# A graph layer's edge stage: an eight-group ring for gathered rows, unrolled gathers, and a split normalisation before the second gather stage

## What was changed

The ring of gathered Q rows holds 8 groups. The third group is gathered in the block before, behind the scatter of K. The remaining gathers and VectorE's groups are written out without a loop, and the gathers take their row numbers where they lie, so ScalarE's copies go. The first group's edge attributes are loaded ahead of K. In the block before the second layer's gathers, the inverse roots are found in two parts (tiles 0 to 14 and 15 to 24), ScalarE makes the stored rows straight from `x_sb` for four of the five tile groups, and VectorE makes the last; the normalised rows themselves are made in the next block. The mask that carries a running sum on is copied into PSUM and read from there.

```diff
-AHEAD = 2
+AHEAD = 3
+GQ = 8
-        qr = sb_high(qr_ctx, "qr", [E, GI, G, D])
+        qr = sb_high(qr_ctx, "qr", [E, GQ, G, D])
# the block before, GpSimd
-                for g in range(AHEAD):
-                    for u in range(G): ...
+                for g in range(AHEAD - 1):
+                    gather(g)
                 pool.wait_ge(s_pos, 1)
                 for t in range(T):
...
+                gather(AHEAD - 1)
                 pool.wait_ge(s_kst, 16 * T)
# edge stage, sync
-                sp.dma_start(loc[:, 0, :], ...)
-                load_k(sp, 0)
-                sp.wait_ge(s_eaz, 1)
+                sp.dma_start(loc[:, 0, :], ...)
+                sp.wait_ge(s_eaz, 1)
+                load_ea(0, 0, True)
+                load_k(sp, 0)
+                sp.wait_ge(s_eaz, 2)
+                load_locals(0, 0)
# edge stage, GpSimd
-                    pool.wait_ge(s_staged, n + g - AHEAD + 1)
-                    pool.sem_inc(s_open, 1)
-                            in_offset=bass.IndirectOffsetOnAxis(ap=src_s[:, g, u:u + 1], axis=0)).then_inc(s_got[g], 16)
-                for g in range(AHEAD, GI):
-                    gather(0, g)
-                with pool.Fori(1, EITER) as i:
-                    for g in range(GI):
-                        gather(i * GI, g)
+                for n in range(AHEAD, NK):
+                    if n >= GQ:
+                        pool.wait_ge(s_free, n - GQ + 1)
+                    for u in range(G):
+                        nc.gpsimd.indirect_dma_start(out=qr[:, n % GQ, u, :], out_offset=None, in_=q_rows,
+                                                     in_offset=bass.IndirectOffsetOnAxis(ap=src_t[:, n, u:u + 1], axis=0))\
+                          .then_inc(s_got[n % GQ], 16)
# edge stage, ScalarE
-                        act.wait_ge(s_free, i * GI + g + AHEAD + 1)
-                        act.sem_inc(carrier, 1)
-                        stage(bass.ds(i * GI + g + AHEAD, 1), (g + AHEAD) % GI)
# edge stage, VectorE
-                with v.Fori(0, EITER) as i:
-                    for g in range(GI):
+                for n in range(NK):
+                    g, row, at = n % GI, qr[:, n % GQ], slice(n * G, (n + 1) * G)
# before the second layer's gathers, VectorE
+                for part in PARTS6:                       # slice(0, 3), slice(3, NG)
+                    for i in range(part.start, part.stop):
+                        add_outputs(i)
+                    tiles = slice(part.start * G, part.stop * G)
+                    link(nc.vector.tensor_scalar(sq6[:, tiles], mv6[:, tiles, 1], LN_EPS, None, ALU.add))
+                    inverse_root(v, inv_dev6[:, tiles], sq6[:, tiles], root_t[:, tiles])
+                    link(nc.vector.tensor_tensor(scale6[:, tiles], inv_dev6[:, tiles], rsq_deg[:, tiles], ALU.mult))
+                    nc.vector.scalar_tensor_tensor(shift6[:, tiles], mv6[:, tiles, 0], -1.0, scale6[:, tiles], ALU.mult, ALU.mult)\
+                      .then_inc(s_mv6, 1)
+                for t in range((NG - 1) * G, T):
+                    last = nc.vector.tensor_scalar(yt[:, t, :], x_sb[:, t, :], mv6[:, t, 0:1], scale6[:, t:t + 1],
+                                                   ALU.subtract, ALU.mult)
# ScalarE
-                        last = nc.scalar.activation(yt[:, t, :], n_sb[:, t, :], ACT.Copy, scale=rsq_deg[:, t:t + 1])
+                        last = nc.scalar.activation(yt[:, t, :], x_sb[:, t, :], ACT.Identity, bias=shift6[:, t:t + 1],
+                                                    scale=scale6[:, t:t + 1])
# the second layer's gather stage, VectorE
+                for t in range(T):
+                    nc.vector.tensor_scalar(n_sb[:, t, :], x_sb[:, t, :], mv6[:, t, 0:1], inv_dev6[:, t:t + 1],
+                                            ALU.subtract, ALU.mult)
+                dve_order.link(v, nc.vector.tensor_copy(goes_on[:, 0:J], same[:]))
-                            sums(n, u), prev, same[:, n * G + u:n * G + u + 1], fr[:, n % GI, u, :], ALU.mult, ALU.add))
+                            sums(n, u), prev, goes_on[:, n * G + u:n * G + u + 1], fr[:, n % GI, u, :], ALU.mult, ALU.add))
```

More of the change, by code:

```diff
@@ L227, in sem1 @@
             return sems1[-1]
-        s_got = [sem(f"rows{g}_gathered") for g in range(GI)]
+        s_got = [sem(f"rows{g}_gathered") for g in range(GQ)]
         qr_ctx = ExitStack()
-        qr = sb_high(qr_ctx, "qr", [E, GI, G, D])
+        qr = sb_high(qr_ctx, "qr", [E, GQ, G, D])
         with ExitStack() as st:
@@ L366, in _, with gather @@
                 pool.wait_ge(s_qst, 32 * NG)
-                for g in range(AHEAD):
+                def gather(g):
                     for u in range(G):
@@ L663, in build @@
         s_webd, s_ea = sem1("we_loaded"), [sem1(f"ea{g}_loaded") for g in range(GI)]
-        s_staged, s_open = sem1("indices_staged"), sem1("gathers_open")
         s_loc = [sem1(f"locals{g}_loaded") for g in range(GI)]
@@ L674, in build @@
             we2 = sb(st, "we2", [2 * ED, 2 * H])
-            src_s = sb(st, "src_s", [E, GI, G], I32)
             kp = sb(st, "kp", [3 * R, KB, D], BF16)
@@ L717, in _ @@
             def _(sp):
-                sp.dma_start(loc[:, 0, :], locals_[0:G * E].partition_broadcast(3 * R)).then_inc(s_loc[0], 16)
-                load_k(sp, 0)
-                sp.wait_ge(s_eaz, 1)
                 def load_ea(i, g, tail):
@@ L740, in _ @@
                 last_i, last_g = REST // G // GI, REST // G % GI
-                with sp.Fori(0, last_i) as i:
+                sp.dma_start(loc[:, 0, :], locals_[0:G * E].partition_broadcast(3 * R)).then_inc(s_loc[0], 16)
+                sp.wait_ge(s_eaz, 1)
[3 more added lines that the diff above has]
+                load_locals(0, 0)
+                for g in range(1, GI):
+                    load_ea(0, g, True)
+                    load_locals(0, g)
+                with sp.Fori(1, last_i) as i:
                     for g in range(GI):
@@ L762, in _ @@
             def _(pool):
-                def gather(n, g):
-                    pool.wait_ge(s_staged, n + g - AHEAD + 1)
-                    pool.sem_inc(s_open, 1)
+                for n in range(AHEAD, NK):
+                    if n >= GQ:
+                        pool.wait_ge(s_free, n - GQ + 1)
                     for u in range(G):
-                        nc.gpsimd.indirect_dma_start(
-                            out=qr[:, g, u, :], out_offset=None, in_=q_rows,
-                            in_offset=bass.IndirectOffsetOnAxis(ap=src_s[:, g, u:u + 1], axis=0)).then_inc(s_got[g], 16)
-                for g in range(AHEAD, GI):
-                    gather(0, g)
-                with pool.Fori(1, EITER) as i:
-                    for g in range(GI):
-                        gather(i * GI, g)
+                        nc.gpsimd.indirect_dma_start(out=qr[:, n % GQ, u, :], out_offset=None, in_=q_rows,
+                                                     in_offset=bass.IndirectOffsetOnAxis(ap=src_t[:, n, u:u + 1], axis=0))\
+                          .then_inc(s_got[n % GQ], 16)
                 for s in sems0:
@@ L787, in _ @@
                 act.sem_inc(s_esk, GI)
-                def stage(at, g):
-                    nc.scalar.activation(src_s[:, g, :], src_t[:, at, :].rearrange("p a u -> p (a u)"), ACT.Copy)\
-                      .then_inc(s_staged, 1)
                 def k_onehots(slot, k_slot, turn):
@@ L838, in _ @@
             def _(pe):
-                pe.wait_ge(s_cntz, 1)
-                pe.wait_ge(s_webd, 32)
-                nc.tensor.matmul(psC[0:P, 0:T], zb[:], zb[:, 0:T], start=True, stop=False, skip_group_check=True)
                 pe.sem_inc(s_ead, GI)
                 pe.sem_inc(s_ohu, GI)
+                pe.wait_ge(s_cntz, 1)
+                nc.tensor.matmul(psC[0:P, 0:T], zb[:], zb[:, 0:T], start=True, stop=False, skip_group_check=True)
+                pe.wait_ge(s_webd, 32)
                 with pe.Fori(0, EITER) as i:
@@ L886, in _ @@
                                  skip_group_check=True).then_inc(s_cnt, 1)
-                pe.wait_ge(s_free, GI + NK)
+                pe.wait_ge(s_free, NK)
                 for h in range(H):
@@ L903, in k_onehots @@
                     last.then_inc(s_kt, 1)
-                v.sem_inc(s_free, GI)
-                nc.vector.memset(ea[:], 0.0).then_inc(s_eaz, 1)
                 nc.vector.memset(we2[:], 0.0).then_inc(s_webz, 1)
+                nc.vector.memset(ea[:, 0, :], 0.0).then_inc(s_eaz, 1)
                 nc.vector.memset(zb[:], 0.0).then_inc(s_cntz, 1)
+                nc.vector.memset(ea[:, 1:GI, :], 0.0).then_inc(s_eaz, 1)
                 for n in range(2):
@@ new lines, in _ @@
+                for n in range(NK):
+                    g, row, at = n % GI, qr[:, n % GQ], slice(n * G, (n + 1) * G)
+                    k_onehots((n + 1) % GI, K_SLOT[(n + 1) % GI], (n + 1) // GI)
+                    v.wait_ge(s_ohu, n + 1)
```

(53 more changed lines are left out.)

## The computation

```python
# first graph layer, on n = layernorm(x)
Q, K, V = n @ Wq, n @ Wk, n @ Wv
score = (Q[src] * K[tgt]).reshape(E, 8, 32).sum(-1) * 32 ** -0.5 + edge_attr @ We
attn  = segment_softmax(score, tgt)              # max and sum over the edges of a target
x     = x + (segment_sum(attn * V[tgt], tgt) @ Wo + bo)
x     = x + expert_layer_0(layernorm(x))
# second graph layer, on n = layernorm(x)
t1    = n @ W1
msg   = (t1[src] + (n[src] * n[dst]) @ W2) / (sqrt(out_deg[src]) * sqrt(out_deg[dst]))
x     = x + normalise(leaky_relu(where(in_cnt > 0, t1 + segment_sum(msg, dst), 0) + b))
x     = x + expert_layer_1(layernorm(x))
```

## Where the time went without the edit

| what | value |
|---|---|
| time, median of 3 runs | 2508.56 us (2501.33 to 2509.01) |
| the profiled execution's own time | 2509.94 us |
| its span in the trace | 2507.8 us |
| busy share: PE, DVE, ACT, POOL | 59%, 44%, 34%, 43% |
| gathers of the edge stage (L768), 410 of them | 396.4 us busy, 967 ns each |
| gathers of the second layer (L1793), 420 of them | 397.2 us busy, 946 ns each |
| DMA busy and granted TensorE clock in the third of 40 slices (125 to 188 us) | 8 and 6 tenths |

### Profiler output for the unedited kernel

One profiled execution on the slowest core, in us unless ns is written; L12 is line 12 of the kernel. 1 busy time (PEld: TensorE's weight loads), 2 busy tenths in 40 slices (PEclk: granted clock), 3 DMA queues, 4 the chain that ended last, 5 costly groups with the idle time before them and its releaser, 6 DMA issues. The chain is left out here.

```text
span 2507.8 us, 34526 instructions
## 1 busy us (share of the span) xinstructions
PE 1479.6 (59%) x9103; PEld 1248.8 (50%) x9104; DVE 1110.5 (44%) x2671; ACT 860.2 (34%) x1831; POOL 1072.1 (43%) x1126
## 2 busy tenths in 40 slices
PE   5528888888854885999800000000047649999992
PEld 4426666666643564899700000000036549999992
DVE  6438677777756333111153333333346751111113
ACT  4326555556521442343311111111111214343430
POOL 1627777777703000222227777777750012222220
PEclk9869787778776887999955555555569569999996
DMA  4385555555451100655446666666630149999996
GB/s 114 107 165 160 154 156 152 155 154 153 136 114 51 31 20 4 198 195 196 161 128 210 210 210 209 209 210 215 205 119 0 52 149 340 330 344 338 334 345 200
DMA packets 264213, 434.49 MB, mean 173 GB/s; under 512 B 36520, under 2 KB 203959, under 8 KB 264039
## 3 DMA queue, kind: packets, MB, share of 16 engines
q1 hardware_dynamic: 203011, 289.15, 35.5%
q0 software_dynamic: 54768, 141.45, 19.2%
q10 hardware_dynamic: 6388, 3.39, 0.8%
HBM read 342.48 MB, written 91.37 MB: 173 GB/s over the span
## 5 line engine op out<-in xcount | busy, mean ns | idle before, releaser
L1793 POOL DMA_INDIRECT fr<-f_rows,src_i x420 | 397.2, 946 | 181.6 <-issue 127.0
L768 POOL DMA_INDIRECT qr<-q_rows,src_s x410 | 396.4, 967 | 164.0 <-issue 117.6
L2074 PE MATMUL psO<-acc,carry_on 128*125 128x256 f32 x50 | 22.4, 631 | 607.0 <-DVEq L1970 592.2
L1806 DVE SCALAR_TENSOR_TENSOR psA<-psA,same,fr 128x256 f32<-128x256 f32 x420 | 206.8, 492 | 323.9 <-DMA fr<-f_rows,src_i 302.7
L867 PE MATMUL psK<-kp,oh_k 126*128 x1680 | 294.9, 337 | 70.0 <-DVE qr L937 68.7
L2074 PEld LDWEIGHTS psO<-acc,carry_on 128*125 128x125 f32 x50 | 15.6, 325 | 613.5 <-DVEq L1970 592.5
L867 PEld LDWEIGHTS psK<-kp,oh_k 126*128 126x128 bf16 x1680 | 195.1, 116 | 165.1 <-issue 87.2
L1819 ACT ACTIVATE acc<-psA 128x1280 f32<-128x1280 f32 x84 | 103.9, 1237 | 433.8 <-DVEq L1809 432.7
L1600 ACT ACTIVATE m1hT<-m1psH,m1par 128x128 f32<-128x128 f32 x448 | 128.1, 368 | 252.1 <-PE m1psH L1620 252.1
L1620 PEld LDWEIGHTS m1psH<-m1xT,m1w 128*128 128x128 f32 x1792 | 211.3, 194 | 2.8
L1620 PE MATMUL m1psH<-m1xT,m1w 128*128 128x128 f32 x1792 | 211.5, 277 | 0.0
(11 more groups left out here) (448 smaller groups left out, 2406.6 us busy)
## 6 DMA issues: line engine op xcount, KB each, us to landing
m1w<-in_L_ffn_W_dram SPq DMA_DIRECT2D x112, 1024.0 KB, 7.1
run_rows<-acc SPq DMA_DIRECT2D x84, 640.0 KB, 3.7
m0w<-in_L_ffn_Wd_dram SPq DMA_DIRECT2D x32, 1024.0 KB, 5.1
loc<-locals_ SPq DMA_DIRECT2D x85, 157.5 KB
ea<-in_edge_attr_dram SPq DMA_DIRECT2D x84, 140.0 KB
yt<-y SPq DMA_DIRECT2D x15, 560.0 KB
m1b<-in_L_ffn_b_dram SPq DMA_DIRECT2D x56, 128.0 KB, 8.9
fr<-f_rows,src_i POOLq DMA_INDIRECT x420, 2.9
```

Source lines behind the costliest of these rows:

```text
L768: nc.gpsimd.indirect_dma_start(out=qr[:, g, u, :], out_offset=None, in_=q_rows, in_offset=bass.IndirectOffsetOnAxis(ap=src_s[:, g, u:u + 1 ...
L1793: nc.gpsimd.indirect_dma_start(out=fr[:, n % GI, u, :], out_offset=None, in_=f_rows, in_offset=bass.IndirectOffsetOnAxis(ap=src_i[:, n * G ...
L1806: dve_order.link(v, nc.vector.scalar_tensor_tensor(sums(n, u), prev, same[:, n * G + u:n * G + u + 1], fr[:, n % GI, u, :], ALU.mult, ALU. ...
```

## Measured

Run time went down by 0.88%.

The changed kernel takes 2485.41 us (median of 5 runs, 2480.68 to 2489.71) against 2506.79 us before (5 runs): a ratio of 0.9912, 95% interval 0.9892 to 0.9933. That is 21.4 us less, about half of the 41 us that were forecast, and outside the range. The profiled execution took 2480.68 us, its span 2478.9 us; it is the fastest of its five, so the pair of traces (29 us apart) shows more than the medians do.

What follows compares the result with a forecast made beforehand. GpSimd's issue of gathers was taken to bound both gather stages. About 35 us from the edge stage's earlier start and some 6 us from the roots, 41 us saved, gave 2467 us, range 2456 to 2483.

Steps and rivals of the forecast that it cites:

- the 41 us that were forecast: Whole kernel: about 35 us saved in the edge stage and some 6 us before the second layer's gathers.
- some 35 us were forecast: Edge stage: last gather 38 us sooner, less GpSimd's wait of some 2 us and perhaps 5 more.
- the late start and its cause: Edge stage: GpSimd idles until 167.72 us, row-number copies queued behind 23.70 us of issuing K's loads; gathers would begin about 136.5.
- the roots: Block before the second gathers: only the last two tile groups come late, plus about 3 us of roots; rows some 6 us sooner.
- The normalised rows and the mask in PSUM: Second layer's gather stage: GpSimd paces it, so the moved normalised rows and the mask in PSUM cost nothing.
- the price of the full ring: Edge stage: first slot free at 170.4 us, sixth group due at 168; GpSimd waits some 2 us, perhaps 5 more.
- The sentence that a deeper ring buys nothing: Edge stage: five gathers take 6.36 us, consumers can take the next group after 5.38, so a deeper ring buys nothing.
- slow code: Edge stage, written-out GpSimd and VectorE streams: 7.0 us a group, 52 us against 41 saved, 2520 us; slower had chance 0.02.

## Afterwards

### Why the time fell by half of what was forecast

**What made it faster, and why it fell short.** GpSimd's gathers bound the edge stage before and after: they come 1.27 to 1.28 us apart in every kernel here, five to a group, 84 groups. Nothing made them faster. The change let them start at 135.8 us instead of 167.7, because they no longer wait for copies of row numbers that stood in ScalarE's queue behind the issue of K's loads, and the ring of 8 groups let 25 of them run, besides the 15 issued a block earlier, before the first slot was needed again. The stage's last reduce starts at 669.5 us instead of 693.3, 23.8 us sooner, where some 35 us were forecast: GpSimd stood 13.2 us before a full ring, because the early gathers slowed the loads of K for which the consumers wait. Splitting the inverse roots gave 6.0 us more, as forecast: 36.0 us instead of 42.0 from the first add to the first gather of the second layer.

**Right: the late start and its cause.** The forecast had gathers begin at about 136.5 us; they began at 135.8. It had five fewer of them left in the stage, and there were 405 instead of 410.

**Right: the roots.** Six us were forecast. The traces show 6.0, and the kernel before with this half alone took 2500.4 us, ratio 0.996 (0.9944 to 0.9976). The normalised rows and the mask in PSUM cost nothing there, as forecast: a sum took 498 ns instead of 493, and the 420 gathers took 524.3 us from first to last start instead of 523.9.

**Wrong: the price of the full ring.** This is the step that failed. The forecast took the first slot to come free at 170.4 us, as in the kernel before, and granted GpSimd "some 2 us, and perhaps 5 more" of waiting for it; its sum for the edge stage, 38 us less the wait, "about 35 us", held 3 us. It named the reason for the 5, gathers that compete with K's loads, and mis-sized it. The first slot came free at 175.84 us and the wait was 13.2 us, 10.8 of it beyond the 0.3 us that lie between gathers anyway: 9.26 us at the first reuse, 2.07 us at the next. With a ring of 11 groups the wait was gone, the gathers took 517.7 us instead of 528.1 from first to last, and the kernel took 2470.11 us, ratio 0.985 against 0.9912. With a ring of 4 the wait was 32.7 us and the ratio 0.9958. The sentence that a deeper ring buys nothing was right of the steady pace and missed where the ring counts: it sets how many gathers run before the consumers start.

**Underneath: what the gathers do to K.** The slot came late because K did, and K came late because the gathers that had been brought forward took their share of the core's 16 DMA engines. Busy time of the stretch in which K is loaded, in three kernels (PE, PEld, DVE, ACT and POOL busy us with counts, then granted clock, DMA share, GB/s). First the kernel before, which gathers nothing there:

```profile
142.60:164.60 22.00, 0.93 (x4) 0.78 (x5) 0.00 (x0) 1.35 (x1) 0.00 (x0) 0.50 1.07 162
```

Then the changed kernel:

```profile
142.60:169.40 26.80, 0.00 (x0) 0.00 (x0) 0.00 (x0) 0.58 (x1) 18.45 (x20) 0.50 1.04 228
```

Then the changed kernel with its gathers held until K had come:

```profile
145.60:163.50 17.90, 0.02 (x1) 0.02 (x1) 0.00 (x0) 0.50 (x1) 0.10 (x1) 0.50 1.04 173
```

The DMA share is full in all three, and with the gathers more bytes have to pass. From the block's first load to K's first product it is 34.3 us with the gathers and 25.4 us with them held: 8.9 us. In the kernel before it is 29.4 us, so that the net delay of the first product is 4.8 us. There the edge attributes were loaded behind K and landed last; TensorE took their product just ahead of K's:

```profile
163.92 0.90 PE L855 MATMUL psE<-ident,ea 128*128 128x128 f32 x3 [15.97 <-DMA ea<-in_edge_attr_dram]
```

That loading them first saves the 4 us between 29.4 and 25.4 fits this, but the order of the loads was not tried by itself. The Trainium skill's page "DMA: Bandwidth & Descriptors", section "Issuing engines are not separate DMA queues", states that transfers started by different engines run on the same 16 DMA engines and interleave; the 8.9 us agree. The forecast had read that DMA was 8 tenths busy in a slice of 63 us of the profile; over the stretch itself it was full.

The edge stage's account, from the line of its gathers: 135.8 + 404 intervals of 1.2805 us + 10.8 us of waiting = 663.9 us for the last start. The forecast's terms, 136.5 + 404 intervals of 1.27 us + 3 us of waiting, put that start at 652.6 us. Of the 11.3 us between them the wait is 7.8 and the longer interval 4.2, less 0.7 for the earlier start. A gather took 976 ns in the mean instead of 967; it was 977 ns with the ring of 11, and 969 ns with the ring of 4 and with the gathers held. Why it grows when gathers run further ahead was not tried.

**The rest of the gap is not in the changed stretches.** Of the 41 us forecast these give 23.8 + 6.0 = 29.8 us in the traces; the two measurements of the changed kernel, by their medians, 21.4 and 24.6 us. Two things outside them show in the traces.

The first is the last block, which the change does not touch: it loads the second expert layer's outputs and adds them. From the last scatter of these outputs to the end of the kernel it takes 46.9 us in the kernel before and 48.6 us in it with the split roots alone, but 49.8 to 51.5 us in all six traces of kernels with the changed edge stage, some 3 us more. The issue of the loads there, first the kernel before, then the changed one:

```profile
2472.93 18.96 SPq L2119 DMA_DIRECT2D yt<-y  x20
```

```profile
2439.50 21.99 SPq L2134 DMA_DIRECT2D yt<-y  x20
```

Why these loads are slower was not tried.

The second is TensorE's clock in products that the change does not touch. The stretch of the 320 first products of the first expert layer's gate, the same columns: first the kernel before, then the changed one in both of its traces, then the changed one with a ring of 11.

```profile
816.30:963.90 147.60, 130.99 (x578) 91.11 (x578) 41.65 (x127) 64.72 (x143) 0.00 (x0) 0.90 0.07 21
```

```profile
792.40:936.90 144.50, 127.89 (x578) 88.94 (x578) 41.62 (x127) 64.67 (x143) 0.00 (x0) 0.92 0.07 21
```

```profile
797.70:935.90 138.20, 121.48 (x578) 84.76 (x578) 41.65 (x128) 64.70 (x144) 0.00 (x0) 0.96 0.08 22
```

```profile
785.60:920.30 134.70, 118.09 (x578) 82.81 (x578) 41.68 (x127) 64.65 (x143) 0.00 (x0) 0.99 0.08 23
```

The same work takes 134.7 to 147.6 us as the mean granted clock goes from 0.99 to 0.90 of its full speed, that is, from nearly all of it at the upper of the clock's two levels (2.4 GHz) to a mix with the lower (1.2 GHz); and one and the same kernel took 144.5 and 138.2 us. How far medians move with it was not measured; single runs of the changed kernel lie between 2478.37 and 2489.71 us. Whether the slower last block and the clock account for all of the remaining 5 to 8 us stays open: the edge part without the roots measured a ratio of 0.9931 (0.9909 to 0.9952), 17 us by that ratio, where its trace shows the stage's end 24.6 us sooner.

**Not seen: slow code.** The strongest way to be slower was that written-out streams would make a group take 7.0 us. Without the waits a group took 6.40 us, against 6.36 before.

### What to carry to other kernels

When a stream of gathers is brought forward, look at what else moves data in the stretch that it moves into: if the DMA share there is full, the earlier gathers delay whatever the consumers wait for first, and the ring must hold what comes in until those have started. Size such a ring by that time over the time of a group, plus the groups gathered beforehand, not by the steady pace: here 34 us to K's first product and 6 more to the first free slot, at 6.4 us a group, are over 6 groups, with 3 beforehand; 8 slots were too few and 11 enough. And price a stretch by its own window, not by a slice of the profile that averages it with its neighbours.

### What the runs showed of the hardware

Where the edge attributes were loaded first, K's first product came 25.4 and 26.1 us after the block's first load with none or five of the stage's gathers ahead of it, and 33.0 to 35.4 us after it in the four traces with 20 and more. In the two kernels with the attributes behind K, which gather nothing there, it came after 29.4 and 30.3 us. With the gathers held the stretch moved 173 GB/s, with them 228 GB/s, at a DMA share of 1.04 in both, so the gathers' rows moved more bytes in a unit of DMA time than K's loads did. The untouched stretch of 320 matmuls took 134.7 us at a mean granted clock of 0.99 and 147.6 us at 0.90; the changed kernel, traced twice, took 138.2 us at 0.96 and 144.5 us at 0.92.
